# Two halves for the last feed-forward row, gate copies on VectorE, and warm matmuls placed anew, in a two-layer metaformer kernel

## The chip, the cores and the metric

The kernel runs on all 8 cores of one Trainium2 chip. Every core runs the same program on its own data. The metric is the device time of the slowest core in microseconds (us). Each core has TensorE for matmuls (PE in the rows, its weight loads PEld), VectorE (DVE), ScalarE (ACT), GpSimd (POOL) and SyncE (SP), which issues the DMAs here. A matmul reads SBUF and writes PSUM; the other engines take results out of PSUM.

## What is computed

The input is `x`, 32 frames of 56 x 56 positions with 96 channels, as 4 videos of 8 frames. Two layers follow, each a token mixer and a feed-forward network (FFN), both with a residual:

```python
# layer 0
x = x + conv0(ln(x)); x = x + ffn(ln(x))
# layer 1
x = x + conv1(ln(x)); x = x + ffn(ln(x))

def conv0(x):
    ...                               # over the 8 frames of a video: xt @ w_ft -> ctx_t, gates_t
    for l, k in enumerate([k_t0, k_t1]):            # 3 and 5 taps
        ctx_t = gelu(dwconv1d(ctx_t, k))
        ctx_all_t = ctx_all_t + ctx_t * gates_t[..., l:l + 1]
    ctx_all_t = ctx_all_t + gelu(jnp.mean(ctx_t, axis=1, keepdims=True)) * gates_t[..., L:L + 1]
    mod_t = ctx_all_t @ w_ht + b_ht
    ...                               # over space: x @ w_f -> q, ctx, gates; 3x3 and 5x5 in the same way
    ctx_all = ctx_all + gelu(jnp.mean(ctx, axis=(1, 2), keepdims=True)) * gates[..., L:L + 1]
    mod = ctx_all @ w_h + b_h
    return (q * mod * mod_t) @ w_proj + b_proj

def conv1(x):                         # depthwise 5x5
    gate = conv(x) * alpha + bias
    return gate * x + x

def ffn(x):                           # inputs, weights, products in fp8 (5, 2), sums in fp16
    return q(q(relu(q(q(x) @ W1) + b1)) @ W2) + b2
```

## The kernel before, in words

**Tiling.** Two cores share a video and each owns four of its frames. The image is cut into `R` = 28 row pairs of 112 positions (56 x 2); one "row" is such a pair for the four frames, a tile of 112 partitions by 4 x 96 channels. Most steps run once a row; those of stage B run once for each of 48 pairs of channels, those of stage G for each of 24 groups of four channels.

**Stages.** A: the norm and the three input matmuls of each row. B: for each channel pair the two spatial convolutions (matmuls against banded weights) and the two temporal ones, gelu, and the gated sums; `spat` holds the spatial result, `second` (by its other name `temp`) the temporal one. Between B and C, four small steps make the spatial mean rows: matmuls of `sums` (line 628), a gelu on ScalarE (858), matmuls against `wh` (634), an addition on VectorE (1067). C with F0: for each row the transposes of the spatial and the temporal context (`tr_s`, line 672, and `tr_t`, line 678), modulation, projection and residual, and, some rows behind, the FFN of layer 0 and the norm of layer 1. G: the 5x5 convolution of layer 1, its gate and residual. F1: the FFN of layer 1, and the store.

**Order of the work.** There is no scheduler. Five programs, one for each engine, are written by hand and run in their own order; they meet at semaphores only. Inside a stage each is a software pipeline: `turns(count, lead, tail, turn)` counts k up and calls `turn`, which names its steps with the index that is due, so `f(y, k - 5)` does step `y` of row k - 5. The order of the calls inside `turn` is the engine's order. Between stages stand full waits: `after_B(eng)` (lines 278 to 281) waits for all spatial outputs (`b_outs`), all temporal ones (`b_outt`) and all channel sums (`b_sum`), `after_C` (283 to 286) for all residuals, FFN results and norms of layer 0, since the next stage uses the same memory again.

**The steps that matter here.**

- `keep_warm` (line 486) issues matmuls of the identity with itself, whose result nobody reads, so that TensorE has work at the end of A, around the mean rows (three times four), and between C and G (20). In float32 a matmul shows as two passes in the trace, so four count as x8.
- At the start of B, ScalarE's stages `stage_s` (799), `stage_t` (809) and `stage_up` (804) lay out the inputs of TensorE's first spatial matmul (574), and `pack_gates` (791 to 794) copies the gate columns into `sgate` and `tgate`, which VectorE's and GpSimd's products read.
- At the end of B, `out_t` (1051) adds up the temporal result of a pair out of GpSimd's products (1212, 1222; summed at 1045) and the matmuls of line 611, and `frame_sums` (1017) gives the channel sums.
- Behind the mean rows ScalarE runs a Sqrt of one column (860), which loads the table that the norms of C need, and then `after_B`.
- In F0 and F1 the chain of a row is: transpose, `hid` (654) on TensorE, eviction `h16` (881) on ScalarE, `relu` on VectorE, a cast `h8` (889, ScalarE in even rows; 1103, VectorE in odd ones), `y` (663) on TensorE, eviction `y16` (895), bias `yb` (1118) on VectorE, residual `res` (1263) on GpSimd. In C the norm of layer 1 follows: statistics `bn_d` (295), `sd_d` (304), `rstd_d` (309), and on GpSimd `scale_d` (1269 and 317).
- G reads `g_x` (1293) and the bands `g_w`, which SP loads in 24 blocks from DRAM (five ahead of G, each of the others when a buffer comes free) and GpSimd trims (328). Line 591 is the matmul against such a band, in B too. The first gate of G is line 928.

The lines that the change speaks of, shortened:

```python
turns(PAIRS, 2, 0, turn)
keep_warm(B_S1, WARM_C)
pe.wait_ge(b_sum, PAIRS)
...
keep_warm(B_S1, WARM_C)
pe.wait_ge(c_g3, 1)
...
keep_warm(B_S1, WARM_C)
after_B(pe)
```

Of the kernel before, what the change touches and what calls it, by code (L numbers as in the profile page):

```python
# [45 lines left out]
NS = SLABS  # L46
X8_COLS = OWN * C + 128 - C
# [20 lines left out]
def metaformer(nc, x, strips, frame_taps, weights, ffn_weights_in, constants, out):  # L68
# [100 lines left out]
    cursor[0] = c_from  # L169
    c_q = place("c_q", [C, 2, HALF], F32)  # L170
    c_x = place("c_x", [POS, 2, OWN, C], F32)
    c_sT = place("c_sT", [CG + 1, 2, HALF], F32)
    c_tT = place("c_tT", [C + 1, 2, HALF], F32)
    c_prod = place("c_prod", [C + 1, 2, HALF], F32)
# [5 lines left out]
    with ExitStack() as ctx:  # L180
# [8 lines left out]
        B_T1, B_S1, B_T2, B_S2, B_TM = 0, 1, 2, (3, 5), (4, 6, 7)  # L189
# [7 lines left out]
        WARM_A, WARM_B, WARM_C, WARM_G = 8, 16, 4, 20  # L197
# [85 lines left out]
        def after_C(eng):  # L283
            eng.wait_ge(c_out, R)
            eng.wait_ge(sF[0].out, R)
            eng.wait_ge(nD.normed, R)
# [24 lines left out]
        def norm_centre(pool, s, n, src, dst):  # L311
            pool.wait_ge(s.stats, n + 1)
            nc.gpsimd.tensor_tensor(dst, src, wide(moment(s.slot + n % s.depth, 1, OWN), OWN), ALU.subtract).then_inc(s.centred, 1)
# [7 lines left out]
        h16_slot = lambda l, n: f_h16_third[:] if n % h16_bufs[l] == 2 else f_h16[:, n % h16_bufs[l]]  # L321
        h8_cols = lambda u: f_h8[:, u, 0:HB * HALF].rearrange("p (m n) -> p m n", m=HB)
        x_row = lambda n: spat[:, OWN * n:OWN * n + OWN, 0:C]
        a_slot = lambda n: a_x[:, n % XBUF]
# [8 lines left out]
        def turns(count, lead, tail, turn):  # L333

            for k in range(-lead, count + tail):
                turn(k, lambda op, n, *h: op(n, *h) if 0 <= n < count else None)

# [12 lines left out]
        def _(sp):  # L350
# [60 lines left out]
            def store_out(n):  # L411
                sp.wait_ge(sF[1].out, n + 1)
                sp.dma_start(out[n], x_row(n)).then_inc(f_stored, 16)
# [44 lines left out]
            after_B(sp)  # L458
            for u in range(2):
                sp.wait_ge(a_q_stored[u], 16 * (R // 2))  # L460

            def turn(k, c):
                c(load_q, k)
                c(load_res, k)
# [7 lines left out]
            for n in range(R):  # L472
                store_out(n)
            sp.wait_ge(f_stored, 16 * R)
# [3 lines left out]
        def _(pe):  # L478
# [135 lines left out]
            def turn(k, b):  # L614
                b(s1, k + 2)
                b(t2, k + 1)
                if k % 2 == 1:
# [7 lines left out]
            keep_warm(B_S1, WARM_C)  # L625
# [4 lines left out]
            keep_warm(B_S1, WARM_C)  # L630
# [5 lines left out]
            keep_warm(B_S1, WARM_C)  # L636
            after_B(pe)

            def tr_f(l, n):
# [5 lines left out]
                for j in range(OWN):  # L645
# [3 lines left out]
            def hid(l, n):  # L649
# [3 lines left out]
                for m in range(HB):  # L653
                    mm = nc.tensor.matmul(ps[:, f_bank(l, n) + m, 0:HALF], w1q[l][:, 128 * m:128 * m + 128], f_xT[:, n % DEPTH, :], start=True, stop=True)  # L654
                mm.then_inc(sF[l].h_mm, 1)

            def y(l, n):
# [3 lines left out]
                for j in range(OWN):  # L661
# [13 lines left out]
            def tr_t(n):  # L675
                pe.wait_ge(c_sT_ready, n + 1)
# [28 lines left out]
            def turn(k, c):  # L705
                f = layer(0, c)
# [8 lines left out]
            turns(R, 0, 6, turn)  # L715
# [20 lines left out]
            turns(R, 1, 4, turn)  # L736
# [3 lines left out]
        def _(act):  # L740
# [49 lines left out]
            def pack_gates():  # L790
                nc.scalar.activation(sgate[:], slabs[:, :, C:C + 2].rearrange("p s g -> p g s"), ACT.Copy).then_inc(b_gates, 1)
                nc.scalar.activation(tgate[0:OWNP], temp[0:OWNP, :, C:C + 3].rearrange("p k g -> p g k"), ACT.Copy).then_inc(b_gates, 1)

                nc.scalar.activation(tgate[OWNP:2 * OWNP, 2], temp[0:OWNP, :, C + 2], ACT.Copy).then_inc(b_gates, 1)

# [47 lines left out]
            def turn(k, b):  # L843
# [4 lines left out]
                if k == -3:  # L848
                    pack_gates()
# [10 lines left out]
            nc.scalar.activation(table_warm[:, 0:1], ones[:], ACT.Sqrt)  # L860
# [513 lines left out]
```

## Time and profile before

| what | us |
|---|---|
| median of 3 runs (lowest, highest) | 654.88 (654.53, 657.46) |
| the profiled execution's own time | 654.18 |
| its span, first to last instruction, on the slowest core (3) | 652.3 |
| spans of cores 0 to 7 | 646.8, 650.5, 644.8, 652.3, 650.7, 649.4, 649.0, 647.7 |
| busy on core 3: PE, DVE, ACT, POOL | 586.4, 528.9, 460.6, 342.0 |
| mean granted TensorE clock on core 3 | 0.921 |

The profile is of one execution, and its times are those of core 3 unless a row says otherwise. About 1.9 us of the execution lie outside the span. The busy share of 90% for PE holds the idle-time matmuls as well and says little about a limit: the engines hand work on to one another, and which of them is waited for changes from stage to stage. In the rows the granted clock (PEclk) is the share of TensorE's full speed, 1.00 being 2.4 GHz and 0.50 being 1.2 GHz. A bracket behind a row gives the idle time of the engine ahead of it and what ended it.

### The profile page before, as it was taken

What the parts mean: (1) busy time and instruction counts of PE and PEld (TensorE: products, weight loads), DVE (VectorE), ACT (ScalarE), POOL (GpSimd) and SP (SyncE); (2) the same over time, 40 slices, a digit from 0 to 9 for tenths busy, and PEclk for the clock granted to TensorE, in tenths of its full rate; (3) what the DMA queues carried; (4) which work ended last, traced back from release to release, by engine and by line L of the source; (5) the groups of instructions that cost most, each with busy time, mean ns of one, the idle gap of its engine ahead of it and who ended that gap; (6) DMA issues with size and microseconds to landing.
All of it is one profiled execution on the core that took longest, in us unless ns stands there. A gap on an engine that the chain in (4) does not pass through costs nothing. (4 is left out here: it accounts for less than half of the span.)

```text
span 652.3 us, 14849 instructions; the slowest of 8 cores (644.8 to 652.3 us)
## 1 busy us (share of the span) xinstructions
PE 586.4 (90%) x5028; PEld 501.2 (77%) x5028; DVE 528.9 (81%) x1420; ACT 460.6 (71%) x898; POOL 342.0 (52%) x406
## 2 busy tenths in 40 slices
PE   5999999899999999999899999999869996677774
PEld 4899988798888888888778877777559995344452
DVE  4777776359999999999968999999855666999995
ACT  3665666688888888888528888888722222798895
POOL 5333343145555556665425788888885663022245
PEclk9999999999999999999989999999879999655666
DMA  8655627237755565542038322222007991012223
GB/s 225 168 156 173 182 87 226 90 89 181 178 163 161 124 177 164 133 132 57 1 91 230 106 72 68 72 76 66 12 1 185 234 251 43 0 47 52 57 52 95
DMA packets 37048, 76.30 MB, mean 117 GB/s; under 512 B 16458, under 2 KB 25098, under 8 KB 36782
## 3 DMA queue, kind: packets, MB, share of 16 engines
q1 hardware_dynamic: 36974, 75.36, 43.1%
q8 instruction: 41, 0.67, 0.4%
q14 instruction: 33, 0.27, 0.1%
HBM read 65.71 MB, written 15.23 MB: 124 GB/s over the span
## 5 line engine op out<-in xcount | busy, mean ns | idle before, releaser
L1263 POOL TENSOR_TENSOR spat<-spat,f_y 112x384 f32<-112x384 f32 x56 | 53.9, 964 | 76.9 <-DVE f_y L1118 76.9
L1212 POOL TENSOR_TENSOR p1t<-g1t,tgate 64x392 f32<-64x392 f32 x48 | 48.6, 1013 | 77.7 <-DVE acct L1045 69.7
L663 PEld LDWEIGHTS ps<-w2q,f_h 128*128 128x128 fp8e5 x672 | 42.5, 116 | 52.8 <-issue 31.6
L317 POOL TENSOR_TENSOR a_x<-a_x,st_rstd 112x768 f32<-112x768 f32 x28 | 41.1, 1469 | 65.1 <-DVE st_rstd L309 65.0
L663 PE MATMUL ps<-w2q,f_h 128*128 128x96 fp8e5 x672 | 49.2, 238 | 23.5 <-ACT f_y L895 20.1
L591 PE MATMUL ps<-g1s,b_w 112*112 112x108 f32 (+1 forms) x576 | 64.4, 261 | 0.3 <-DVE spat L1034 0.3
L591 PEld LDWEIGHTS ps<-g1s,b_w 112*112 112x112 f32 x576 | 63.6, 178 | 0.6 <-issue 0.6
L591 PE MATMUL ps<-g_x,g_w 112*112 112x108 f32 (+1 forms) x576 | 60.5, 267 | 3.8 <-POOL g_x L1293 2.7
L591 PEld LDWEIGHTS ps<-g_x,g_w 112*112 112x112 f32 x576 | 59.1, 182 | 5.3 <-issue 4.7
L881 ACT ACTIVATE f_h<-ps 128x1344 f16<-128x1344 f32 x47 | 60.6, 1289 | 1.3 <-PE ps L654 0.6
L654 PE MATMUL ps<-f_xT,w1q 96*128 96x448 fp8e5 x168 | 54.2, 442 | 2.9 <-ACT f_h L881 2.2
L537 PEld LDWEIGHTS ps<-w_all,a_xB 97*128 97x128 f32 x392 | 48.1, 191 | 11.3 <-issue 11.3
L304 ACT ACTIVATE st_rstd<-stats,cols 112x4 f32<-112x4 f32 (+1 forms) x112 | 31.1, 296 | 31.0 <-DVE stats L295 30.9
L295 DVE BATCH_NORM_STATS2 stats<-spat 112x6 f32<-112x192 f32 x168 | 51.5, 347 | 1.8 <-POOL spat L1263 0.8
L1094 DVE TENSOR_SCALAR f_h<-f_h,b1q 128x448 f16<-128x448 f16 x141 | 50.0, 408 | 1.9 <-ACT f_h L881 1.9
L928 ACT ACTIVATE ps<-ps,cols,gate_in 112x448 f32<-112x448 f32 x24 | 16.7, 697 | 49.1 <-PE ps L591 49.1
L1051 DVE TENSOR_TENSOR second<-acct,ps 64x196 f32<-64x196 f32 x96 | 49.5, 516 | 0.7
L1009 DVE TENSOR_TENSOR b_wt<-tmix,consts 128x512 f32<-128x512 f32 x48 | 34.1, 711 | 18.1 <-PE ps L583 17.9
L1222 POOL TENSOR_TENSOR p2t<-g2t,tgate 64x392 f32<-64x392 f32 x48 | 48.6, 1013 | 0.0
L537 PE MATMUL ps<-w_all,a_xB 97*128 97x99 f32 x392 | 47.6, 273 | 0.0
L809 ACT ACTIVATE b_tx<-second 128x392 f32<-128x392 f32 x48 | 44.5, 928 | 0.0
L975 DVE COPY second<-ps 128x396 f32<-128x396 f32 (+1 forms) x56 | 29.1, 519 | 16.9 <-PE ps L537 14.1
(122 smaller groups left out, 1639.8 us busy)
## 6 DMA issues: line engine op xcount, KB each, us to landing
b_w<-strip_copies SPq DMA_DIRECT2D x24, 593.2 KB, 6.1
g_w<-strip_copies SPq DMA_DIRECT2D x24, 593.2 KB, 7.5
b_w<-strip_copies SPq DMA_DIRECT2D x24, 397.2 KB, 6.0
a_x<-in_x SPq DMA_DIRECT2D x28, 336.0 KB, 3.3
q_scratch<-a_q SPq DMA_DIRECT2D x28, 168.0 KB, 2.7
c_q<-q_scratch SPq DMA_DIRECT2D x28, 168.0 KB, 2.4
c_x<-in_x SPq DMA_DIRECT2D x28, 168.0 KB, 2.3
y<-spat SPq DMA_DIRECT2D x28, 168.0 KB, 2.8
```

The source lines that it names most:

```text
L295: op = nc.vector.bn_stats(stats[:, s.slot + n % s.depth, i, :], src[:, 2 * i:2 * i + 2, :].rearrange("p t c -> p c t"))
L537: mm = nc.tensor.matmul(ps[:, A_T[h], CG * (b - lo):CG * (b - lo) + CG], a_xB[:, n % 2, TP * b:TP * b + TP], wft[:, :], start=True, stop=True)
L591: mm = nc.tensor.matmul(o[:, lo:hi], w[:, POS * (1 - off):POS * (2 - off)], rhs[:, lo + off * OWN:hi + off * OWN], start=(i == 0), stop=(i ...
L654: mm = nc.tensor.matmul(ps[:, f_bank(l, n) + m, 0:HALF], w1q[l][:, 128 * m:128 * m + 128], f_xT[:, n % DEPTH, :], start=True, stop=True)
L663: mm = nc.tensor.matmul(ps[:, F_Y, C * j:C * j + C], f_h8[:, n % 2, HALF * m + POS * j:HALF * m + POS * j + 128], w2q[l][:, m, :], start=( ...
L809: nc.scalar.activation(b_tx[:, p % 2], t_block_cols(p, TP), ACT.Copy).then_inc(b_tx_in, 1)
L881: nc.scalar.activation(h16_slot(l, n), ps[:, f_bank(l, n):f_bank(l, n) + HB, 0:HALF], ACT.Copy).then_inc(sF[l].h16, 1)
L1051: op = nc.vector.tensor_tensor(temp[0:OWNP, :, 2 * p + g], acct[0:OWNP, p % 2, g], ps[OWNP * g:OWNP * g + OWNP, B_TM[p % 3], 0:NT], ALU.add)
L1094: op = nc.vector.tensor_scalar(h16_slot(l, n)[:, m, :], h16_slot(l, n)[:, m, :], b1q[l][:, m:m + 1], 0.0, ALU.add, ALU.max)
L1212: nc.gpsimd.tensor_tensor(p1t[0:OWNP, p % 2], g1t[0:OWNP, p % 2], both(tgate[0:OWNP, 0]), ALU.mult).then_inc(b_p1t, 1)
L1222: nc.gpsimd.tensor_tensor(p2t[0:OWNP, p % 2], g2t[0:OWNP, p % 2], both(tgate[0:OWNP, 1]), ALU.mult).then_inc(b_p2t, 1)
L1263: nc.gpsimd.tensor_tensor(x_row(n), x_row(n), f_y[:, n % DEPTH], ALU.add).then_inc(sF[l].out, 1)
```

## The change

It has six parts.

1. The last row of both FFNs, and of the norm of layer 1 behind F0, is worked as two units of two frames each: 29 units (`UNITS`) in place of 28 rows in all steps of the FFN, the norm and the store. The steps of the convolution of layer 0 still run by row (`rows_only`).
2. `pack_gates`, the three copies into `sgate` and `tgate`, moves from ScalarE to VectorE.
3. The warm matmuls around the mean rows become 4 (before the last two temporal sums), 6 (before the means), 4 (before the mean rows) and 5 (inside `tr_t(0)`); none stands before `tr_s(0)`, which waits for the gates and the spatial outputs only. TensorE's `after_B` moves into `tr_t(0)`, and the three PSUM banks of the temporal sums are used in another order.
4. ScalarE's Sqrt of one column, and its `after_B`, move into `tT_c(0)`, behind the first spatial copy of C.
5. VectorE adds the mean rows ahead of `after_B`. The ones rows of `c_sT` and `c_prod` are written by GpSimd ahead of its `after_B`, that of `c_tT` behind it; five buffers change places in SBUF for that.
6. SP loads the first two `c_q` ahead of `after_B`, the first two `c_x` behind it.

```diff
+UNITS = R + 1
...
-        B_T1, B_S1, B_T2, B_S2, B_TM = 0, 1, 2, (3, 5), (4, 6, 7)
+        B_T1, B_S1, B_T2, B_S2, B_TM = 0, 1, 2, (3, 5), (7, 4, 6)
...
-        WARM_A, WARM_B, WARM_C, WARM_G = 8, 16, 4, 20
+        WARM_A, WARM_B, WARM_TAIL, WARM_MEANS, WARM_ROWS, WARM_TR, WARM_G = 8, 16, 4, 6, 4, 5, 20
...
+        row_of = lambda n: min(n, R - 1)
+        frames = lambda n: OWN if n < R - 1 else OWN // 2
+        x_unit = lambda n: spat[:, slabs_of(n), 0:C]
...
+                if k == PAIRS - 1:
+                    keep_warm(B_S1, WARM_TAIL)
                 if k % 2 == 1:
                     b(tm, k - 1)
                     b(tm, k)
...
-            keep_warm(B_S1, WARM_C)
+            keep_warm(B_S1, WARM_MEANS)
             pe.wait_ge(b_sum, PAIRS)
...
-            keep_warm(B_S1, WARM_C)
+            keep_warm(B_S1, WARM_ROWS)
...
-            keep_warm(B_S1, WARM_C)
-            after_B(pe)
+            pe.wait_ge(b_gates, 3)
+            pe.wait_ge(b_outs, PAIRS)
...
             def tr_t(n):
+                if n == 0:
+                    keep_warm(B_S1, WARM_TR)
+                    after_B(pe)
                 pe.wait_ge(c_sT_ready, n + 1)
...
-            turns(R, 0, 6, turn)
+            turns(UNITS, 0, 6, turn)
...
-                if k == -3:
-                    pack_gates()
...
-            nc.scalar.activation(table_warm[:, 0:1], ones[:], ACT.Sqrt)
-            after_B(act)
...
             def tT_c(n):
+                if n == 0:
+
+                    nc.scalar.activation(table_warm[:, 0:1], ones[:], ACT.Sqrt)
                 act.wait_ge(c_trt, n + 1)
                 if n - 1 > 0:
                     act.wait_ge(c_mt, n - 1)
+                if n == 0:
+                    after_B(act)
...
+            def pack_gates():
+                nc.vector.tensor_copy(sgate[:], slabs[:, :, C:C + 2].rearrange("p s g -> p g s")).then_inc(b_gates, 1)
...
+                if k == -2:
+                    pack_gates()
...
+            mean_rows()
             after_B(dve)
-
-            dve.wait_ge(c_rows, 1)
...
-            for t in (c_tT, c_prod):
-                nc.vector.memset(t[C:C + 1], 1.0).then_inc(c_ones, 1)
...
+            nc.gpsimd.memset(c_sT[C:CG + 1], 1.0).then_inc(c_s_ones, 1)
+            nc.gpsimd.memset(c_prod[C:C + 1], 1.0).then_inc(c_ones, 1)
+            pool.wait_ge(c_ones, 1)

             after_B(pool)
-            nc.gpsimd.memset(c_sT[C:CG + 1], 1.0).then_inc(c_s_ones, 1)
-            pool.wait_ge(c_s_ones, 1)
+            nc.gpsimd.memset(c_tT[C:C + 1], 1.0).then_inc(c_ones, 1)
```

On ScalarE, at the start of B, this is the order before (`b_su` and `b_tx` are the staged inputs, `spat` and `second` what A left):

```order
L799 ACTIVATE b_su<-spat 112x2x112
L809 ACTIVATE b_tx<-second 128x392
L791 ACTIVATE sgate<-spat 112x224
L792 ACTIVATE tgate<-second 64x588
L794 ACTIVATE tgate<-second 64x196
L804 ACTIVATE b_su<-spat 56x232
```

and now:

```order
L814 ACTIVATE b_su<-spat 112x2x112
L824 ACTIVATE b_tx<-second 128x392
L819 ACTIVATE b_su<-spat 56x232
L814 ACTIVATE b_su<-spat 112x2x112
L832 ACTIVATE g1s<-ps 112x224
```

The three gate copies have left ScalarE; on VectorE they stand behind the second of the first temporal bands (`b_wt`).

On TensorE, at the end of B and the start of C, this is the order before (`sums` are the channel sums, `g_cols` the gelu of the means, and line 489 is the warm matmul):

```order
L611 MATMUL ps<-g2t,consts 64x196 x4
L489 MATMUL ps<-consts 128x128 x4
L628 MATMUL ps<-cols,sums 96x1 x4
L489 MATMUL ps<-consts 128x128 x4
L634 MATMUL ps<-w_all,g_cols 100x96 x4
L489 MATMUL ps<-consts 128x128 x4
L672 MATMUL ps<-consts,spat 99x112 x4
L678 MATMUL ps<-consts,second 96x96 x7
L687 MATMUL ps<-c_sT,tmix 96x112 x4
```

and now, line 505 being the warm matmul:

```order
L505 MATMUL ps<-consts 128x128 x4
L627 MATMUL ps<-g2t,consts 64x196 x4
L505 MATMUL ps<-consts 128x128 x6
L646 MATMUL ps<-cols,sums 96x1 x4
L505 MATMUL ps<-consts 128x128 x4
L652 MATMUL ps<-w_all,g_cols 100x96 x4
L690 MATMUL ps<-consts,spat 99x112 x4
L505 MATMUL ps<-consts 128x128 x5
L699 MATMUL ps<-consts,second 96x96 x7
L708 MATMUL ps<-c_sT,tmix 96x112 x4
```

The warm run that stood before the spatial transposes (672, now 690) now stands between them and the temporal ones, and a new run precedes the last temporal sums.

On GpSimd, at the end of C, this is the order before (residual of the last row, norm of the last two rows, then the first trim of a band):

```order
L1263 TENSOR_TENSOR spat<-spat,f_y 112x4x96
L1269 TENSOR_TENSOR d_mr<-stats,st_rstd 112x4
L317 TENSOR_TENSOR second<-spat,st_rstd 112x384
L1269 TENSOR_TENSOR d_mr<-stats,st_rstd 112x4
L317 TENSOR_TENSOR second<-spat,st_rstd 112x384
L328 TENSOR_TENSOR g_w<-g_w,consts 112x4x5x4
```

and now:

```order
L1291 TENSOR_TENSOR spat<-spat,f_y 112x2x96
L1297 TENSOR_TENSOR d_mr<-stats,st_rstd 112x4
L319 TENSOR_TENSOR second<-spat,st_rstd 112x384
L1291 TENSOR_TENSOR spat<-spat,f_y 112x2x96
L1297 TENSOR_TENSOR d_mr<-stats,st_rstd 112x2
L319 TENSOR_TENSOR second<-spat,st_rstd 112x192
L1297 TENSOR_TENSOR d_mr<-stats,st_rstd 112x2
L319 TENSOR_TENSOR second<-spat,st_rstd 112x192
L334 TENSOR_TENSOR g_w<-g_w,consts 112x4x5x4
```

The residual of the last half unit comes behind the norm of row 26, and the norm of two half units follows it.

## Rows read from the trace of the kernel before

**Rows 1.** Windows, core 3: us; busy PE, PEld, DVE, ACT, POOL; PEclk, DMA share, GB/s.
```profile
126.00:131.00 5.00, 2.40 (x19) 2.13 (x20) 0.00 (x0) 4.26 (x9) 0.31 (x1) 1.00 0.07 20
324.00:328.00 4.00, 4.00 (x22) 4.00 (x23) 3.83 (x10) 1.66 (x3) 0.00 (x0) 0.50 0.00 0
487.20:490.00 2.80, 2.75 (x16) 2.78 (x17) 0.00 (x0) 0.00 (x0) 2.80 (x4) 0.57 0.00 0
493.00:496.00 3.00, 3.00 (x33) 3.00 (x32) 1.45 (x3) 0.70 (x1) 2.34 (x3) 1.00 0.82 217
```

**Rows 2.** The same view of core 1, start of B.
```profile
126.00:131.00 5.00, 3.82 (x18) 3.33 (x19) 0.00 (x0) 3.66 (x7) 0.75 (x1) 0.63 0.03 7
```

**Rows 3.** Timeline of core 3, A to B: start, length, engine, line, operation, tiles.
```profile
121.91 3.76 PE L489 MATMUL ps<-consts 128*128 128x128 f32 x32
...
124.39 0.61 ACT L791 ACTIVATE sgate<-spat 112x224 f32<-112x224 f32 x1
...
126.76 0.62 ACT L804 ACTIVATE b_su<-spat 56x232 f32<-56x232 f32 x1
...
127.52 0.42 PE L574 MATMUL ps<-b_su,b_w 112*112 112x112 f32 x2 [1.85 <-ACT b_su L804]
...
132.04 0.71 DVE L1009 TENSOR_TENSOR b_wt<-tmix,consts 128x512 f32<-128x512 f32 x1 [7.91 <-PE ps L583]
```

**Rows 4.** Timeline of core 3, B to C.
```profile
321.30 0.55 PE L611 MATMUL ps<-g2t,consts 128*64 128x196 f32 x4 [0.94 <-DVE second L1051]
321.60 1.28 DVE L1045 TENSOR_TENSOR acct<-p1t,p2t 64x392 f32<-64x392 f32 x1
...
322.80 0.37 DVE L1017 TENSOR_REDUCE sums<-ps 112x8 f32<-112x224 f32 x1
...
325.03 1.28 ACT L860 ACT_TABLE_LOAD   x1
325.14 0.55 DVE L1045 TENSOR_TENSOR acct<-p1t,p2t 64x392 f32<-64x392 f32 x1
...
327.48 1.04 DVE L1051 TENSOR_TENSOR second<-acct,ps 64x196 f32<-64x196 f32 x2
...
327.84 1.97 PE L489 MATMUL ps<-consts 128*128 128x128 f32 x8
...
328.60 0.56 DVE L1067 TENSOR_TENSOR tmix<-ps,w_all 100x384 f32<-100x384 f32 x1
...
331.35 0.78 PE L678 MATMUL ps<-consts,second 96*96 96x96 f32 x7 [0.79 <-ACT c_sT L903]
```

**Rows 5.** Timeline of core 3, the end of C and the start of G.
```profile
478.93 5.58 PE L489 MATMUL ps<-consts 128*128 128x128 f32 x40
...
481.93 0.89 POOL L1263 TENSOR_TENSOR spat<-spat,f_y 112x384 f32<-112x384 f32 x1
...
482.85 0.62 DVE L295 BATCH_NORM_STATS2 stats<-spat 112x6 f32<-112x192 f32 x2 [0.82 <-POOL spat L1263]
483.10 0.82 POOL L317 TENSOR_TENSOR second<-spat,st_rstd 112x384 f32<-112x384 f32 x1
...
487.25 4.99 PE L591 MATMUL ps<-g_x,g_w 112*112 112x112 f32 x32 [2.75 <-POOL g_x L1293]
...
491.57 0.70 ACT L928 ACTIVATE ps<-ps,cols,gate_in 112x448 f32<-112x448 f32 x1 [7.76 <-PE ps L591]
```

**Rows 6.** Chain of waits of core 3 in G: start, length, what (24 matmuls a quad).
```profile
487.25 27.82 PE ps L591 x264
...
515.14 2.58 PE ps L591 x24
```

**Rows 7.** Timeline of core 3, the end of F1.
```profile
641.23 1.31 ACT L881 ACTIVATE f_h<-ps 128x1344 f16<-128x1344 f32 x1
...
645.43 0.49 ACT L895 ACTIVATE f_y<-ps 112x384 f16<-112x384 f32 x1 [1.30 <-PE ps L663]
...
648.17 0.88 POOL L1263 TENSOR_TENSOR spat<-spat,f_y 112x384 f32<-112x384 f32 x1 [0.35 <-DVE f_y L1118]
```

## What the change is predicted to do

> **What bounds the kernel now.** I read the spans of the cores first: they lie between 644.8 and 652.3 us, and the slowest, core 3, is the one that the other views show. Then the table of engines by stretch, to see which level of TensorE's clock each junction has: right after the first stage the granted clock is 1.00 (the 2.4 GHz level), at the end of stage B it is 0.50 (1.2 GHz), in the first gated convolution of stage G 0.57, and 1.00 again deeper in G [rows 1]. Core 1 shows that this isn't the same everywhere: in the very stretch in which core 3 has 1.00, it has 0.63 [rows 2]. Last I read the timelines of the four junctions: A to B, B to C, the drain of C into G, and the end of F1. Inside the long stages the edit changes nothing but one row's shape, so the time has to come out of these junctions, and in each I looked for the wait that ends last there.
>
> **A to B.** TensorE stands idle for 1.85 us before its first matmul of B at 127.52, released by ScalarE's `b_su` of line 804, which starts only at 126.76, behind the three gate copies that start at 124.39 [rows 3]. Without the copies that stage starts at 124.39, is done at 124.39 + 0.62 = 125.01, and the matmuls could follow 0.14 later, as they do now (127.38 to 127.52). The warm stream in front of them ends at 121.91 + 3.76 = 125.67, so it becomes the last thing awaited: **-1.85 us**, not the 2.37 that ScalarE gains. VectorE takes the copies where it is idle for 7.91 us before 132.04 [rows 3], so they lie beside other work; if they cost it as much as they cost ScalarE (2.37), they still end 5 us before its next turn. If the first matmul waited for something else as well, the gain would be 0: the range from -1.85 to 0, taken at its end because the releaser in the row is that `b_su`.
>
> **B to C.** TensorE's path now: the last temporal sums end at 321.30 + 0.55 = 321.85, a warm run, the means (they need `sums`, ready at 322.80 + 0.37 = 323.17), a warm run, the mean rows, a third warm run at 327.84 for 1.97, and then the transposes; the temporal ones, line 678, start at 331.35, while the last temporal output was written at 327.48 + 1.04 = 328.52 and the mean rows' addition was done at 328.60 + 0.56 = 329.16 [rows 4]. So 2.8 us pass between data and use. The change lets the spatial transposes go as soon as the spatial outputs are there, and puts a warm run of five into the wait for the temporal ones. Eight passes at full clock cost 3.76 / 32 x 8 = 0.94 [rows 3]; I price the means and the rows, of eight passes each, like that. The new path: 321.85 + 6/4 x 0.94 = 323.26, means to 324.20, four warm to 325.14, rows to 326.08, spatial transposes (half of the 0.94) to 326.55, ScalarE's copy of them to some 327.1, five warm (5/4 x 0.94 = 1.18) from 326.55 to 327.73. All of it ends before 328.52, when VectorE has finished, so the temporal transposes start at about 328.6 in place of 331.35, and the modulation, which needs the mean rows from 329.16, no later relative to them: **-2.75 us**. VectorE now does the addition ahead of `after_B`, which costs it nothing, since it did so in that order before. The ones rows move to GpSimd. Two memsets are ahead of its wait and one is behind it; that engine stands idle there, and what they cost, if they got into VectorE's way, is a case below. ScalarE's table load now stands in the first turn of C, behind the copy of the spatial transposes: it takes 1.28 in the row [rows 4], so from 327.1 it is done at 328.4, a good half microsecond ahead (with the small dummy function behind it) of 328.6 + 0.78 = 329.38, when the temporal transposes have ended and ScalarE can copy them. Hidden.
>
> The Trainium skill says otherwise ("ScalarE: Activation LUTs", section "What ACT_TABLE_LOAD costs"): a load of 1283 ns and a drain of about 1380 ns, 2.66 us a switch; the trace agrees with the first of these (1.28). By the page the copy could start at 327.1 + 2.66 = 329.8 only, 0.4 late, and the time predicted below would be 649.4. The row decides for me: I take nothing for it.
>
> **C to G.** From the last residual's start at 481.93 GpSimd is in front of everything: its end, 482.82, is followed by the statistics (two instructions, 0.62 in all), the norm's product on GpSimd (0.82 for such a row) and the first conv at 487.25, which waited 2.75 for `g_x` [rows 5]. That is 4.43 from residual to conv. After: the residual of unit 27 is half, ending some 0.35 sooner, 482.47; the norm of row 26 follows as now (482.82 to 483.92, 1.10); the residual of the new unit 28 takes an estimated 0.55 and ends at 484.12. Its chain is the same but for one statistics instruction (0.31) and half a product (0.35): 4.43 - 0.66 = 3.77. Conv at 487.89: **+0.6 us**, since GpSimd does the same work in more instructions and two halves wait in turn. Bounds: if the residual of unit 28 could go before row 26's norm, 1.1 would be won, -0.5; if each of the new instructions cost a whole row's time, +1.9.
>
> **The clock of the first conv.** Line 591's first quad took from 487.25 until its gate at 491.57, 4.32 us; the eleven quads of that piece took 27.82 [rows 6], so (27.82 - 4.32) / 10 = 2.35 each for the others. The first is 1.97 dearer, at a granted 0.57 [rows 1]. The warm run ahead of it ended at 478.93 + 5.58 = 484.51, and TensorE then stood idle [rows 5]. It now starts behind one more unit. I shift it like the residuals, from 481.93 to 484.12 - 0.55 = 483.57, by 1.64, so that it ends at 486.15 and leaves 487.89 - 486.15 = 1.74 idle in place of 2.75. Core 3 kept full clock after an idle of 1.85 [rows 1, 3], core 1 didn't in the same place [rows 2]. So it is near the edge, each core decides by itself, and the slowest of eight counts. Of 1.97 I take two thirds: **-1.3 us**, bounds -1.97 and 0.
>
> **The end of F1.** ScalarE's eviction of the last hidden row, 1.31 at 641.23, becomes half, some 0.6 shorter, ahead of everything left on that engine; but the last part, from the eviction at 645.43 to the end of the last residual (648.17 + 0.88 = 649.05, 3.62 long [rows 7]), gets two half rows in place of one row, with one handover more, which I put at +0.2: **-0.3 us** net, bounds -1.1 (both gains, no handover) and +0.3. I take nothing for the smaller last store.
>
> **The sum.** -1.85 - 2.75 + 0.6 - 1.3 - 0.3 = -5.6 us. The profiled execution took 654.18, so this comes to 648.6 on its basis; the median of the runs shown is 654.88, 0.7 above it, and the fastest 654.53. I add 0.4, between the two: **649.0 us**. A measurement of this kernel can tell 0.5% from no change, which is 3.3 us, so "faster" begins below 651.6.
>
> **Rivals.**
> - *The clock falls in B to C all the same.* It is 0.50 there now [rows 1], and VectorE still sets the pace of the last two channel pairs, so that TensorE has gaps before the new warm runs. Then means and rows take their present time, the rows end at 327.84, spatial transposes run to some 328.8 and five warm passes at 1.97 / 4 each to 331.2: the part gives 0.2 to 0.3 and the time is 651.4. For it: VectorE's rows are unchanged. Against: more warm passes in the two longest gaps. 16%.
> - *The first conv stays at the low clock.* 650.3. For it: core 1 [rows 2]. 11%.
> - *GpSimd's memsets get into VectorE's way.* The same addition of line 1045 took 1.28 at 321.60 and 0.55 at 325.14 [rows 4]; two such delays would cost 1.46: 650.5. The Trainium skill ("SBUF — State Buffer", section "Who interferes with whom") lets a VectorE instruction with two SBUF inputs contend with a GpSimd instruction that reads SBUF, not with one that only writes, so by it this case costs 0; no memset beside such an addition is in these rows. 5%.
> - *Moving the copies doesn't start B sooner*, because another of its inputs comes as late: 650.9. 5%.
> - *Slower: the bands of G become the bound.* Nineteen of the 24 band blocks are loaded inside G, by all cores at once; a core takes in 217 GB/s there with its DMA engines 0.82 busy [rows 1], and the quads behind the first eleven take 2.58 [rows 6] and a little idle time, over the 2.35 of before. If the cores enter G closer together, each block lands later. From 0.3 us per block on all of the gain is lost (19 x 0.3 = 5.7); at 0.35 the time is 649.0 + 6.7 = 655.7, and at 0.5 it is 658.5. Against: the first eleven quads keep 2.35 under the same load. 5%.
>
> **How the numbers follow.** The forecast has 58%; the three smaller misses, 21% together, lie between 650.3 and 650.9 and still count as faster; the rival of B to C, 651.4, lies at the edge, and I give half of it to "same", as other small losses can come on top; the G rival goes mostly to slower. Faster 0.80, same 0.16, slower 0.04. Range: at the low end the gains' bounds together (-1.85 - 2.75 - 0.5 - 1.97 - 1.1 = -8.2, or 646.4), which need all to come true, so 646.0 with the spread of a median; at the high end 652.2, the rival of B to C with 0.8 for the drain. The two leave out less than 2 in 10.
>
> **What would show it.** The first B matmul straight behind the warm stream; three copies on VectorE inside the idle time; granted clock near 1.00 from the means to the first turn of C, and the temporal transposes within 0.3 of the last temporal output; GpSimd's last residual some 2.2 later than the one before it, and the first quad of G at about 2.35. It is wrong where the temporal transposes still wait for a warm run or for ScalarE, where quads of G wait for bands, or where VectorE's last outputs of B come later than now.

## The result and the profile after

The changed kernel takes 647.37 us in the median of four runs (645.95 to 648.81), beside 654.93 for the kernel before: the ratio is 0.9877, with a 95% interval of 0.9841 to 0.9913. It is faster by 7.6 us; 649.0 was forecast. The profiled execution took 645.95, and its slowest core, now core 2, has a span of 644.2 (652.3 before, on core 3). Every ratio compares fast runs alone (in a slow one some cores show a lower granted clock and the time is some per cent longer), and in three of the executions read below (the changed kernel again, gates back on ScalarE, warm runs as before) one core left stage A some 13 us late, so that only the pieces behind A are read of it.

The windows view of the changed kernel, with the columns of [rows 1] (us; busy PE, PEld, DVE, ACT, POOL; PEclk, DMA share, GB/s), at the start of B, at its end, in the first conv and deeper in G:

```profile
121.00:126.00 5.00, 5.00 (x45) 4.86 (x44) 3.78 (x7) 3.62 (x8) 2.10 (x6) 1.00 0.73 207
322.00:326.00 4.00, 3.42 (x34) 3.26 (x34) 3.84 (x9) 2.01 (x4) 0.09 (x1) 1.00 0.00 0
482.20:485.00 2.80, 2.76 (x28) 2.79 (x29) 0.00 (x0) 0.06 (x1) 2.80 (x4) 1.00 0.00 0
488.00:491.00 3.00, 3.00 (x33) 3.00 (x32) 2.17 (x4) 0.70 (x1) 1.81 (x3) 1.00 0.82 231
```

The granted clock is 1.00 in all four; it was 0.50 and 0.57 in the second and third before [rows 1].

The timeline of A to B, which answers to [rows 3]:

```profile
120.93 3.76 PE L505 MATMUL ps<-consts 128*128 128x128 f32 x32
...
123.08 0.48 DVE L1029 COPY sgate<-spat 112x224 f32<-112x224 f32 x1
123.41 0.64 ACT L819 ACTIVATE b_su<-spat 56x232 f32<-56x232 f32 x1
123.49 1.24 DVE L1030 COPY tgate<-second 64x588 f32<-64x588 f32 x1
...
124.53 0.36 PE L590 MATMUL ps<-b_su,b_w 112*112 112x112 f32 x2
...
128.99 0.71 DVE L1024 TENSOR_TENSOR b_wt<-tmix,consts 128x512 f32<-128x512 f32 x1 [3.90 <-PE ps L599]
```

The first matmul of B has no bracket any more: it runs straight out of the warm stream, which reads as ending at 124.69. VectorE did the copies and still stood idle for 3.90 us before its next instruction.

The timeline of B to C, which answers to [rows 4]:

```profile
317.67 1.99 POOL L1245 TENSOR_TENSOR p2t<-g2t,tgate 64x392 f32<-64x392 f32 x2
...
318.80 1.28 DVE L1066 TENSOR_TENSOR acct<-p1t,p2t 64x392 f32<-64x392 f32 x1
...
319.71 0.84 POOL L1266 MEMSET c_sT<- 4x896 f32 x1
320.01 0.37 DVE L1038 TENSOR_REDUCE sums<-ps 112x8 f32<-112x224 f32 x1
...
320.43 1.57 PE L646 MATMUL ps<-cols,sums 112*96 112x1 f32 x8
320.50 0.84 POOL L1267 MEMSET c_prod<- 1x896 f32 x1
320.57 0.38 DVE L1050 TENSOR_TENSOR ps<-ps,sgate 112x224 f32<-112x224 f32 x1
...
322.84 0.87 PE L652 MATMUL ps<-w_all,g_cols 96*100 96x96 f32 x8
...
323.55 0.55 PE L690 MATMUL ps<-consts,spat 112*99 112x112 f32 x4
323.94 1.29 PE L505 MATMUL ps<-consts 128*128 128x128 f32 x10
324.13 0.54 ACT L913 ACTIVATE c_sT<-ps 99x448 f32<-99x448 f32 x1 [1.92 <-PE ps L690]
...
324.68 1.03 DVE L1072 TENSOR_TENSOR second<-acct,ps 64x196 f32<-64x196 f32 x2
324.70 1.28 ACT L918 ACT_TABLE_LOAD   x1
325.74 0.56 DVE L1077 TENSOR_TENSOR tmix<-ps,w_all 100x384 f32<-100x384 f32 x1
...
325.81 0.76 PE L699 MATMUL ps<-consts,second 96*96 96x96 f32 x7 [0.58 <-issue]
...
325.99 0.20 ACT L918 ACTIVATE table_warm<-cols 112x1 f32<-112x1 f32 x1
...
326.60 0.54 ACT L924 ACTIVATE c_tT<-ps 96x448 f32<-96x448 f32 x1 [0.41 <-PE ps L699]
```

VectorE's last temporal output ends at 324.68 + 1.03 = 325.71, and the temporal transposes start at 325.81. Ahead of them TensorE has nothing left to do for 0.58. The bracket's `issue` names no releaser; that the wait is for VectorE is read from the 0.10 between the two, which is the same on all eight cores.

One line of the kernel before is needed further down as well, GpSimd's two products (here line 1245) beside the addition of line 1045 [rows 4], which is line 1066 here:

```profile
320.47 1.98 POOL L1222 TENSOR_TENSOR p2t<-g2t,tgate 64x392 f32<-64x392 f32 x2
```

The timeline of C to G, which answers to [rows 5]:

```profile
475.57 5.97 PE L505 MATMUL ps<-consts 128*128 128x128 f32 x40
...
476.25 0.54 POOL L1291 TENSOR_TENSOR spat<-spat,f_y 112x192 f32<-112x192 f32 x1
...
477.88 0.54 POOL L1291 TENSOR_TENSOR spat<-spat,f_y 112x192 f32<-112x192 f32 x1
...
479.74 0.51 POOL L319 TENSOR_TENSOR second<-spat,st_rstd 112x192 f32<-112x192 f32 x1
...
482.24 7.00 PE L607 MATMUL ps<-g_x,g_w 112*112 112x112 f32 x69 [0.70 <-POOL g_x L1321]
...
484.94 0.70 ACT L943 ACTIVATE ps<-ps,cols,gate_in 112x448 f32<-112x448 f32 x1 [5.80 <-PE ps L607]
```

The wait ahead of the first conv is 0.70 (2.75 before), and the first gate comes 2.70 behind it (4.32 before).

This table is read from the timelines of all eight cores of the two profiled executions. It gives the median of the cores for each piece of the span. The first row runs from the first instruction to VectorE's last copy of stage A; the others follow it. The last two columns are the slowest core of each.

| piece | before | after | difference | core 3 before | core 2 after |
|---|---|---|---|---|---|
| stage A | 121.46 | 121.60 | +0.14 | 122.58 | 121.60 |
| to the first matmul of B | 4.96 | 2.93 | -2.03 | 4.94 | 2.93 |
| B, to the last temporal output | 201.01 | 201.17 | +0.16 | 200.99 | 201.18 |
| to the first temporal transposes | 2.84 | 0.10 | -2.74 | 2.84 | 0.10 |
| C, to its last residual on VectorE | 134.91 | 135.02 | +0.11 | 134.90 | 134.60 |
| drain, to the first conv | 20.88 | 21.81 | +0.93 | 21.00 | 21.83 |
| G, to the last residual | 62.64 | 61.32 | -1.32 | 64.77 | 61.99 |
| F1, to the last residual | 96.56 | 96.72 | +0.16 | 97.03 | 96.53 |
| last store | 3.23 | 2.55 | -0.68 | 3.21 | 3.40 |

The median span falls by 6.1 us (649.2 to 643.15), the slowest by 8.1. The further 2 us lie in how far the slowest stands above the others: 3.1 before, 1.0 after. On cores 1 and 5 of the kernel before, B also took 203.0 and 203.2; none does after.

### The profile page after: what moved, and what is told of

Its sections match the earlier page's. It is cut to its first block and busy times, and to the rows that moved or that the text cites. A ratio compares the mean times of both kernels' runs of the same rounds, so it can differ in the third digit from the quotient of the medians.

```text
span 644.2 us, 14942 instructions; the slowest of 8 cores (642.4 to 644.2 us)
## 1 busy us (share of the span) xinstructions
PE 582.2 (90%) x5048; PEld 498.7 (77%) x5048; DVE 529.5 (82%) x1432; ACT 460.8 (72%) x906; POOL 344.5 (53%) x414
## 5 line engine op out<-in xcount | busy, mean ns | idle before, releaser
L1291 POOL TENSOR_TENSOR spat<-spat,f_y 112x384 f32<-112x384 f32 (+1 forms) x58 | 54.7, 944 | 75.2 <-DVE f_y L1141 75.2
L681 PE MATMUL ps<-w2q,f_h 128*128 128x96 fp8e5 x672 | 50.7, 241 | 22.5 <-ACT f_y L905 20.0
L891 ACT ACTIVATE f_h<-ps 128x1344 f16<-128x1344 f32 (+1 forms) x49 | 60.9, 1243 | 0.7
L607 PE MATMUL ps<-g_x,g_w 112*112 112x108 f32 (+1 forms) x576 | 57.6, 262 | 2.0 <-issue 1.3
L607 PEld LDWEIGHTS ps<-g_x,g_w 112*112 112x112 f32 x576 | 57.0, 178 | 2.6 <-issue 2.6
L672 PE MATMUL ps<-f_xT,w1q 96*128 96x448 fp8e5 (+1 forms) x174 | 55.1, 437 | 3.3 <-ACT f_h L891 2.6
L306 ACT ACTIVATE st_rstd<-stats,cols 112x4 f32<-112x4 f32 (+2 forms) x115 | 31.8, 296 | 30.1 <-DVE stats L297 29.9
L1117 DVE TENSOR_SCALAR f_h<-f_h,b1q 128x448 f16<-128x448 f16 (+1 forms) x147 | 51.0, 400 | 0.6 <-ACT f_h L891 0.4
L319 POOL TENSOR_TENSOR f_x<-f_xn,st_rstd 112x384 fp8e5<-112x384 f32 (+1 forms) x29 | 33.6, 1158 | 17.8 <-DVE st_rstd L311 17.7
```

Of the source, the lines that this page charges most:

```text
L319: nc.gpsimd.tensor_tensor(dst, src, wide(st_rstd[:, s.slot + n % s.depth, 0:count], count), ALU.mult, **cast).then_inc(s.normed, 1)
L607: mm = nc.tensor.matmul(o[:, lo:hi], w[:, POS * (1 - off):POS * (2 - off)], rhs[:, lo + off * OWN:hi + off * OWN], start=(i == 0), stop=(i ...
L672: mm = nc.tensor.matmul(ps[:, f_bank(l, n) + m, 0:POS * frames(n)], w1q[l][:, 128 * m:128 * m + 128], f_xT[:, n % DEPTH, 0:POS * frames(n) ...
L681: mm = nc.tensor.matmul(ps[:, F_Y, C * j:C * j + C], f_h8[:, n % 2, HALF * m + POS * j:HALF * m + POS * j + 128], w2q[l][:, m, :], start=( ...
L891: nc.scalar.activation(h16_slot(l, n), ps[:, f_bank(l, n):f_bank(l, n) + HB, 0:POS * frames(n)], ACT.Copy).then_inc(sF[l].h16, 1)
L1117: op = nc.vector.tensor_scalar(h16_slot(l, n)[:, m, :], h16_slot(l, n)[:, m, :], b1q[l][:, m:m + 1], 0.0, ALU.add, ALU.max)
```

## The experiments

Each kernel ran several rounds beside the kernel before, but for one that ran once; a ratio is to that kernel. Pieces are named as in the table above. The time of the first quad is read here from its first matmul to the first of the second quad (2.42 in the changed kernel, 4.0 on five cores before); the prediction and the expectations for whole rows read it up to the first gate (2.70 and 4.3).

**The changed kernel again**, in two later groups.

> The changed kernel once more, beside the kernels of this group: 0.988 of the time before. Read by stage on all eight cores: 2.93 us from VectorE's last copy of A to the first matmul of B, 0.10 from the last temporal output to the temporal transposes, 21.8 in the drain of C, 2.42 for the first quad of G.

> The changed kernel, beside the next two: 0.986 to 0.988 of the time before.

Measured: 0.9855 (0.9802 to 0.9908) and 0.9839 (0.9801 to 0.9876). The pieces named are as expected, with one exception: on five of the eight cores of the first of these executions the warm run itself reached past the time when `g_x` was ready, and the drain took 22.1 to 22.4. A difference of 0.004 between kernels says nothing here.

**Gates back on ScalarE.**

```diff
+                if k == -3:
+                    pack_gates()          # ScalarE, ahead of stage_up
-                if k == -2:
-                    pack_gates()          # VectorE
```

> The changed kernel with the three gate copies back on ScalarE, between its first temporal stage and its first stage_up. Theory: TensorE's first spatial matmul waits for that stage_up again, 4.95 us behind VectorE's last copy of stage A in place of the 2.93 of the changed kernel, on every core, and nothing behind it gives the 2.0 back: 647.4 + 2.0 = 649.4. Rival: stage B is paced further on by VectorE, so the later start is caught up inside B (B shorter by as much, 647.4). Second rival: the idle time costs the clock at the start of B on some cores, and another 2 us on those.

Measured: 0.9925 (0.9884 to 0.9967). The first piece is 4.95 on every core, so the 2.0 are shown. The second rival came true as well: on seven of eight cores B took 203.0 to 203.3, 2 us longer; the eighth, the one that left A late, kept its clock. The windows of core 3, around and behind its first matmul at 128.6:

```profile
126.00:129.00 3.00, 1.14 (x11) 0.98 (x10) 0.00 (x0) 2.86 (x5) 0.00 (x0) 1.00 0.42 145
129.00:134.00 5.00, 4.21 (x22) 3.69 (x21) 0.00 (x0) 2.91 (x6) 1.51 (x3) 0.58 0.00 0
```

TensorE had been idle for 1.86 us there, and the clock fell behind it. Core 3 of the kernel before had 1.85 and kept it [rows 1, 3]. So what the idle time costs differs from one execution to the next: 2.0 or 4.0. C was about 0.95 shorter in this execution (134.05 in the median), so something behind did give time back; why stays open.

**Warm runs between B and C as before.**

```diff
+            keep_warm(B_S1, 4)
+            after_B(pe)
             # tr_s(0)
-                if n == 0:                # in tr_t
-                    keep_warm(B_S1, WARM_TR)
-                    after_B(pe)
```

> The changed kernel with TensorE's part between B and C as it was before: three warm runs of four, the third ahead of the spatial transposes, with the wait for all of B ahead of them too; none before the last temporal sums, none in the first temporal transposes. Everything else stays changed. Theory: the clock falls there again on most cores, and the first temporal transposes come 2.7 to 2.8 us behind the last temporal output in place of 0.1: 647.4 + 2.7 = 650.1. Rival: it is the moved table load and the moved additions that count; then the gap stays near 0.1 to 0.5 and the time near 647.6. Second rival: the order counts and the clock doesn't: the gap is 1.7, as on the cores of the kernel before that kept the clock longer, and the time 649.0.

Measured: 0.9911 (0.9873 to 0.9949). The gap to the temporal transposes was 2.69 on three cores, as the theory has it, and 1.33 to 1.57 on the other five, nearer to the second rival; the first rival is out. A core of each kind; on core 0:

```profile
323.02 1.53 PE L650 MATMUL ps<-w_all,g_cols 96*100 96x96 f32 x8
324.35 1.97 PE L505 MATMUL ps<-consts 128*128 128x128 f32 x8
326.11 0.95 PE L689 MATMUL ps<-consts,spat 112*99 112x112 f32 x4
327.69 0.78 PE L695 MATMUL ps<-consts,second 96*96 96x96 f32 x7 [0.63 <-ACT c_sT L909]
```

and on core 5:

```profile
323.72 0.87 PE L650 MATMUL ps<-w_all,g_cols 96*100 96x96 f32 x8
324.42 1.08 PE L505 MATMUL ps<-consts 128*128 128x128 f32 x8
326.69 0.60 PE L689 MATMUL ps<-consts,spat 112*99 112x112 f32 x4 [1.19 <-issue]
327.92 0.78 PE L695 MATMUL ps<-consts,second 96*96 96x96 f32 x7 [0.64 <-ACT c_sT L909]
```

The same eight passes take 1.53 or 0.87 and 1.97 or 1.08: the two levels of the clock, granted at 0.50 on core 0 and at 1.00 on core 5 there. On core 5 all that remains is the order, spatial transposes and their copy behind the wait for all of B. So the order is worth some 1.2 (1.33 less the 0.10 of the change) and a fallen clock some 1.4 more (2.69 less 1.33). C took 135.4 in the median, 0.4 more than in the changed kernel; no run shows why.

**No warm matmuls between B and C at all**, the order kept.

```diff
-        ... WARM_TAIL, WARM_MEANS, WARM_ROWS, WARM_TR, ... = ... 4, 6, 4, 5, ...
+        ... WARM_TAIL, WARM_MEANS, WARM_ROWS, WARM_TR, ... = ... 0, 0, 0, 0, ...
```

> The changed kernel with all four warm runs between B and C taken out (4, 6, 4, 5 become 0), its order kept. Theory that the order is what counts: the spatial transposes no longer stand behind the wait for the temporal outputs, and even at the low clock (means and rows 1.6 each) they and their copy end before VectorE's last output, so the gap to the temporal transposes stays at 0.1 to 0.3; the low clock costs at most 1 us in the first rows of C: 647.4 to 648.5. Rival, the warm matmuls count: the gap is 1.3 or more, and the time 649 or more.

Measured: 0.9944 (0.9908 to 0.9980). Both theories are half right. The gap is 0.10 on all cores, as the order alone should give it, but C takes 136.6 to 143.2 in place of 135.0. Its windows on core 7, the slowest:

```profile
326.00:331.00 5.00, 4.72 (x21) 3.83 (x21) 1.73 (x4) 1.78 (x3) 1.11 (x3) 0.50 0.25 71
331.00:336.00 5.00, 5.00 (x26) 4.55 (x26) 1.67 (x5) 1.27 (x3) 0.83 (x1) 0.50 0.22 67
336.00:341.00 5.00, 5.00 (x25) 4.01 (x24) 2.27 (x6) 0.65 (x2) 0.83 (x1) 0.50 0.12 34
341.00:346.00 5.00, 5.00 (x22) 3.57 (x19) 1.33 (x3) 1.60 (x4) 1.65 (x2) 0.51 0.69 188
346.00:351.00 5.00, 5.00 (x48) 4.28 (x47) 3.58 (x9) 3.83 (x6) 1.65 (x2) 1.00 0.43 112
```

From 326 to 346 TensorE is at 1.2 GHz and busy nearly throughout, with 94 matmuls in those 20 us; core 2 of the changed kernel has 172 in the same four windows. The warm matmuls are not for the gap but for the stage behind it. I had put this at 1 us, and it is 1.6 to 8.2.

**The table load back behind the gelu of the means.** One run.

```diff
+            nc.scalar.activation(table_warm[:, 0:1], ones[:], ACT.Sqrt)   # behind g3
-                    nc.scalar.activation(table_warm[:, 0:1], ones[:], ACT.Sqrt)   # in tT_c(0)
```

> The changed kernel with ScalarE's Sqrt, and so its table load, back behind the gelu of the means (its wait for all of B stays where the change put it). Theory: the place of the load is worth nothing here, since there is idle time on ScalarE in both places: load from 322.2 to 323.5 on the clock of the changed kernel's trace, spatial copy at 324.1, temporal transposes 0.10 behind the last temporal output, first temporal copy not more than 0.1 sooner. Rival: a drain behind the load of the size that the notes give (1.4 us) delays the spatial copy; the gap grows by 0.5 to 1.

Measured: 648.95 us in one run; the gap is 0.10 and C 135.03, the same as in the changed kernel. The timeline on its core 1:

```profile
322.88 1.28 ACT L873 ACT_TABLE_LOAD   x1
...
324.17 0.20 ACT L873 ACTIVATE table_warm<-cols 112x1 f32<-112x1 f32 x1
324.18 0.55 PE L690 MATMUL ps<-consts,spat 112*99 112x112 f32 x4
...
324.77 0.54 ACT L915 ACTIVATE c_sT<-ps 99x448 f32<-99x448 f32 x1 [0.40 <-PE ps L690]
```

The load fits there too; its place is worth nothing. Both places show 1.28 and the next activation right behind it.

**Whole rows everywhere, with 20 and with 30 warm matmuls before G.**

```diff
-UNITS = R + 1
+UNITS = R
-        frames = lambda n: OWN if n < R - 1 else OWN // 2
+        frames = lambda n: OWN
```

> The changed kernel without halves: 28 whole rows in both FFNs, the norm and the store. Theory: the halves cost 0.8 us in the drain of C, give about 0.3 at the end of F1, and gain in G only because TensorE stands idle for 0.7 us before its first conv, not for 2.75. So here the drain is 21.0 us (21.8 changed), the idle time 2.7, the granted clock in the first conv is low on at least half the cores and their first quad takes 4.3 us (2.7 changed): 647.4 - 0.8 + 0.3 + 2.0 = 648.9. Rival: the full clock in the first conv comes from what is changed between B and C, not from the halves: the first quad stays at 2.7 and the time is 646.9.

> The kernel without halves, and with 30 warm matmuls before G in place of 20, so that they reach to about 0.4 to 0.7 us before the first conv. Theory: what the halves win in G is won here as well, without their 0.8 in the drain; the first quad takes 2.7 us on all cores: 647.4 - 0.8 + 0.3 = 646.9. Rival: the halves gain in G for another reason (the cores enter it in another order, the bands land sooner), and this time is that of the kernel without halves and 20, 648.9 by the theory there.

Measured: 0.9873 (0.9840 to 0.9907) and 0.9849 (0.9808 to 0.9890). The drain is 20.9 in the median of both, and the last store takes 3.4 and 3.2. With 20, TensorE was idle ahead of the first conv for 1.2 to 2.0 us on five cores, and their first quad took 2.42; for 2.3 to 2.7 on three, and it took 3.35 to 4.03. With 30, it took 2.4 on all eight, but on one core the warm run lasted past the ready `g_x` and the drain rose to 21.8. So halves and warm matmuls cure the clock of the first conv alike, and what decides is the idle time: in the pieces the theory stands, though "at least half the cores" was three. In the time it doesn't show: 648.9 was expected with 20, and 0.9873 is worth 646.6, no more than the changed kernel. The slowest core with 20, core 7:

```profile
482.23 6.95 PE L607 MATMUL ps<-g_x,g_w 112*112 112x112 f32 x52 [2.67 <-POOL g_x L1321]
...
486.54 0.70 ACT L943 ACTIVATE ps<-ps,cols,gate_in 112x448 f32<-112x448 f32 x1 [7.75 <-PE ps L607]
```

**The kernel before with 26 warm matmuls ahead of G.**

```diff
-        WARM_A, WARM_B, WARM_C, WARM_G = 8, 16, 4, 20
+        WARM_A, WARM_B, WARM_C, WARM_G = 8, 16, 4, 26
```

> The kernel before with 26 warm matmuls ahead of G in place of 20, and nothing else. Theory: the idle time ahead of the first conv falls from 1.5 to 2.75 us to under 1.5, no core's clock falls there, the first quad takes 2.42 us on all eight (4.0 on five of them before), the drain stays at 20.9 to 21.0; the slowest core, usually one of those, gains 1.6: 0.9975 of the time before. Rival: which cores lose the clock is settled by what happened earlier in C, so some first quads still take 4.0 and the time is the same.

Measured: 0.9939 (0.9904 to 0.9973). The first quad took 2.42 on all eight cores, with 0.07 to 1.28 idle ahead of it; the drain is 20.9. This one number accounts for a part of the gain without any half. The ratio is lower than the 0.9975 expected, which lies just outside the interval; of the pieces only the 1.6 of the first quad speaks for it, so the rest is not accounted for.

**Halves in F1 only, 26 warm matmuls before G**, twice.

```diff
-        frames = lambda n: OWN if n < R - 1 else OWN // 2
+        frames = lambda n: OWN if n < R - 1 or work_layer[0] == 0 else OWN // 2
-            turns(UNITS, 0, 6, turn)      # C on TensorE; ScalarE, VectorE and GpSimd alike
+            turns(R, 0, 6, turn)
```

> Halves for the last row of F1 only; F0 and the norm behind it by whole rows; 26 warm matmuls before G in place of 20. Theory: halves in F0 cost 0.9 us of drain and are good only for keeping TensorE busy up to the first conv, which six more warm matmuls do as well; halves in F1 are worth 0.7 at the store (2.5 from the last residual to the end in place of 3.2). So the drain is 20.9, the first quad 2.42 on all cores, the store part 2.5, and the time 0.8 to 0.9 below that of the changed kernel beside it. Rival: the drain in whole rows is given back in G, since the bands pace it (sum of drain and G unchanged, time that of the changed kernel).

> Halves in F1 only, 26 warm matmuls before G, once more: whether it stands below the changed kernel when both are timed in one group again. Theory: drain 20.6 to 20.9 (changed kernel 21.8 to 22.4), all else equal, so 0.9 to 1.3 us below it, 0.984 to 0.986 of the time before if the changed kernel has 0.986 to 0.988. Rival: the 0.006 between them in the group before was mostly chance in G and in the start of A, and the two stand within 0.1%.

Measured: 0.9796 (0.9755 to 0.9838) beside 0.9855 for the change, then 0.9822 (0.9777 to 0.9867) beside 0.9839. The drain is 20.73 and 20.90 (22.13 and 21.81 in the change beside them), the first quad 2.42 on all cores, the last store 2.50 and 2.54. Drain and G together, as means over the cores, are 82.7 and 82.3; in the change's three executions 83.2, 83.7 and 83.8. So the drain's gain is not given back in G. Both times the ratio is below that of the change, but the intervals overlap: by its pieces this version is some 0.9 us shorter, and by its time it is at least as fast.

**The first trim out of the drain**, on top of that.

```diff
+                if k == 20:
+                    cut_gw(0)
-            cut_gw(0)                     # ahead of G
```

> The same, with GpSimd's trim of the first band moved out of the drain into turn 20 of C, where GpSimd has idle time. Theory: GpSimd ends the drain, so its 0.32 and the wait ahead of it (0.23) go: drain 20.2 to 20.5, first conv 0.3 to 0.5 sooner, time 0.3 to 0.5 below that of halves in F1 alone. Rival: the trim delays a scale in turn 20 and with it a row of C, by 0.3: no gain.

Measured: 0.9820 (0.9763 to 0.9876). The drain is 20.53, 0.2 to 0.4 shorter, and C the same, so the theory holds for the piece; G was 62.97 in the median of this execution, more than in any other above, and the time shows no gain.

## Why the prediction was right, and where it wasn't

- **A to B: right.** -1.85 was forecast from the warm stream's end; the piece gives -2.03, and B takes 0.16 more. What I passed over is the second price of the idle time: where it costs the clock, B takes 2 us longer (two cores before, seven with the gates put back, four in the kernel before with 26 warm matmuls ahead of G).
- **B to C: -2.75 forecast, -2.74 measured**, by the mechanism named. One step of its working missed: the means took 1.57 at full clock, not 0.94, so that length is not the clock's, and the spatial transposes were done later than I worked out. The slack ate it. The table load was hidden, as the row said: load 324.70 to 325.98, dummy to 326.19, first temporal copy at 326.60 behind the transposes. The Trainium skill's drain of about 1380 ns behind a load ("ScalarE: Activation LUTs", section "What ACT_TABLE_LOAD costs") doesn't show: the load ends at 325.98, and the activation follows it at 325.99.
- **The rival of a fallen clock: didn't happen.** With the warm matmuls in place the granted clock stayed at 1.00 from the means to the first rows of C on all eight cores, in the repeats too. Its price, 651.4, put the cost into the gap and none into C, and it isn't tested, since no run has the low clock together with the new warm runs. The nearest one, without any, shows that the gap can stay at 0.10 at the low clock and that C pays instead, with up to 8 us on single cores. That its ratio of 0.9944 is worth 651.3 here is a coincidence.
- **GpSimd's memsets: no cost**, as forecast. Beside the one at 320.50, VectorE's line 1050 took 0.38, as it did before with no memset beside it. The one at 319.71 covers the end of the addition with two SBUF inputs (line 1066, 318.80 to 320.08), and that took 1.28, as it did before with no memset near it (line 1045, 321.60 to 322.88 [rows 4]). In both kernels it ends 0.42 or 0.43 behind GpSimd's products, which end at 319.66 now and ended at 322.45 before. All eight cores show the same (1.27 to 1.29). By the Trainium skill ("SBUF — State Buffer", section "Who interferes with whom") a VectorE instruction with two SBUF inputs contends with a GpSimd instruction that reads SBUF, not with one that only writes it. This trace agrees, with 1.28 beside the products whether a memset follows or not, and 0.55 alone. Parts 5 and 6 of the change were not taken back by themselves, so what they give alone isn't shown.
- **Drain: +0.6 forecast, +0.8 on the slowest cores, +0.9 in the median.** The order of GpSimd was right to 0.05: from the start of the residual of unit 27 to the end of that of 28 it was 484.12 - 481.93 = 2.19 by my sum and 478.42 - 476.25 = 2.17 in the trace. Of the 0.2 beyond it, 0.16 lie ahead: the residual of unit 27 starts 476.25 - 460.41 = 15.84 behind C's last residual on VectorE, and started 481.93 - 466.25 = 15.68 behind it before.
- **First conv: -1.3 forecast.** The clock stayed up on all eight cores, and on the five on which it had fallen the first quad went from 4.0 to 2.42, 1.6. The idle time was 0.70, not 1.74: the warm run started 15.2 us behind C's last residual (12.7 before, 14.3 by my shift), since the two half units hold the last `y` up by more than the residuals, and it took 5.97 in place of 5.58, with about 2.7 us of it at the granted 0.50 in place of 1.9.
- **End of F1: the total was near by luck, both steps wrong.** -0.3 was forecast and some -0.5 measured. It was to come from ScalarE's halved eviction (1.31, now 0.72) with nothing for the store. F1 didn't get shorter (+0.16), and the last store did: 2.55 in place of 3.23 in the median, though 3.40 on the slowest core.
- **Slower through the bands of G: didn't happen.** G took 60.6 to 62.6 on all cores.
- **The sum was 2 us short of the measured time.** The median core fell by 6.1, near the -5.6 of the sum. But the time is that of the slowest of eight, and before, the cores drew lots at three places: the clock at the start of B, at its end and in the first conv. The core in the profile had lost two of them and was late in stage A by chance as well (122.58). I took one lot, the first conv, at two thirds, and left out that taking all three away draws the slowest core towards the others. How much of the 2 us is that, and how much the luck of one execution in A and G, these runs don't separate. The two later ratios of the change, 0.9855 and 0.9839, also lie below the 0.991 that was forecast, so the shortfall isn't that of one group alone.

## What to carry to other kernels

At a junction between stages, ask first what TensorE does while it waits: idle time costs its own length, and may cost as much again in the stage behind it by the clock, and not in every execution. Matmuls that nobody reads pay there, but their place counts: put them into a wait whose end is set by another engine, never ahead of an instruction whose data is already there. Splitting the last item of a pipeline shortens the last store, and lengthens a drain in which the engine at the end pays for every instruction.

## What the runs showed of the hardware

- After about the same idle time of TensorE (1.85 to 1.87 us) the clock fell on two of eight cores in one execution of the kernel before, on seven in the kernel with the gates put back, and on four in the kernel before with 26 warm matmuls ahead of G, whose stage B starts in the same way.
- In the kernel without warm matmuls a core stayed at 1.2 GHz for 20 us with TensorE busy 4.7 to 5.0 of every 5.0 us, and the cores differed: C took 136.6 on two of them and over 142 on three.
- Eight matmul passes with a single column took 1.57 us in the changed kernel, with a granted clock of 1.00 from 320.40 to 322.00, and 1.57 in the kernel before, where it was 0.70 from 323.20 to 324.60. Eight passes of 96 columns took 0.87 at the one level and 1.53 at the other.
